# A norm pass on ScalarE, a quantiser step on GpSimd, and another order of groups in the last pair of heads

## The diff under test

Three things change. The last pass of both norms (`ln0b`, `ln1b`: subtract the mean, multiply by the inverse root) moves from VectorE to ScalarE, as `scale * x + bias`; GpSimd makes the bias, minus mean times inverse root, in two operations on one column each behind the inverse root. The quantiser's sixth step (`max` with 1, times a constant) moves from VectorE to GpSimd, so the quantiser goes VectorE, GpSimd, VectorE ahead of its last two steps; this holds for both quantisers of the feed-forward and for that of the weights at the start. And the last pair takes its groups in the order 0, 4, 1, 5, 2, 6, 3, 7 instead of 4, 0, 5, 1, 6, 2, 7, 3, with the tables of buffers and of runs made from the whole sequence. The estimated durations follow, and so the order of all steps in `lay_out`.

```diff
-QSTEPS = 8
-ORDER = [4, 0, 5, 1, 6, 2, 7, 3]
+QSTEPS = 7
+ORDERS_OF_PAIRS = [[4, 0, 5, 1, 6, 2, 7, 3]] * LAST + [[0, 4, 1, 5, 2, 6, 3, 7]]
+LAST_ORDER = ORDERS_OF_PAIRS[LAST]
+SEQUENCE = [(p, g) for p in range(PAIRS) for g in ORDERS_OF_PAIRS[p]]
+BUFFER = {0: 0, 1: 1, 2: 0, 3: 1, 4: 2, 5: 3, 6: 2, 7: 3}
...
-        steps[("ln0a", x)] = Step(v, 1060, [("add", LAST, g)] + old("sum", 3), 6)
-        steps[("rs0", x)] = Step(pl, 300, [("ln0a", x)], 0)
-        steps[("ln0b", x)] = Step(v, 900, [("rs0", x)], 6)
+        steps[("ln0a", x)] = Step(v, 1060, [("add", LAST, g)], 6)
+        steps[("rs0", x)] = Step(pl, 450, [("ln0a", x)], 0)
+        steps[("ln0b", x)] = Step(a, 550, [("rs0", x)] + old("sum", 3), 3)
...
-            steps[("q1", x, s)] = Step(v, big[s], [last] + (old("fin1", 1) if s == 1 else old("q1", 1, QSTEPS - 1)), 4)
+            after = [last] + (old("fin1", 1) if s == 1 else old("q1", 1, QSTEPS - 1))
+            if s == 5:
+                steps[("e1", x)] = Step(pl, 870, [last], 0)
+                after.append(("e1", x))
+            steps[("q1", x, s)] = Step(v, big[s], after, 4)
             last = ("q1", x, s)
-        steps[("fin1", x)] = Step(pl, 2700, [last], 0)
+        steps[("fin1", x)] = Step(pl, 1450, [last], 0)
...
-        steps[("ln1b", x)] = Step(v, 760, [("rs1", x)], 5)
+        steps[("ln1b", x)] = Step(a, 550, [("rs1", x)], 3)
...
             def rsqrt(w, x, g):
                 pool.wait_ge(var_ready[w], x + 1)
                 pool.tensor_tensor(rstd[w][:, g, :], veps[w][:, g, :], neg_half[:, :],
-                                   ALU.pow).then_inc(rstd_ready[w], 1)
+                                   ALU.pow).then_inc(root_ready[w], 1)
+                pool.wait_ge(root_ready[w], x + 1)
+                for t in range(GT):
+                    ins = pool.tensor_scalar(nbias[w][:, g, t:t + 1], mv[w][:, g, t, 0:1], rstd[w][:, g, t:t + 1], -1.0,
+                                             ALU.mult, ALU.mult)
+                ins.then_inc(rstd_ready[w], 1)
+
+            def magic_numbers(w, q, b):
+
+                pool.wait_ge(power_ready[w], q + 1)
+                pool.tensor_scalar(b, b, 1.0, HALF_MAGIC, ALU.max, ALU.mult).then_inc(magic_ready[w], 1)
...
+            def norm_apply(w, x, g):
...
+                for t in range(GT):
+                    ins = act.activation(dst[:, t, :], src[:, t, :], ACT.Identity, bias=nbias[w][:, g, t:t + 1],
+                                         scale=rstd[w][:, g, t:t + 1])
+                ins.then_inc(normed[w], 1)
...
                 elif st == 4:
-                    ins = dve.tensor_scalar(b.bitcast(U32), a.bitcast(U32), EXPONENT, None, ALU.bitwise_and)
-                elif st == 5:
-                    ins = dve.tensor_scalar(b, b, 1.0, HALF_MAGIC, ALU.max, ALU.mult)
-                elif st == 6:
+                    dve.tensor_scalar(b.bitcast(U32), a.bitcast(U32), EXPONENT, None,
+                                      ALU.bitwise_and).then_inc(power_ready[w], 1)
+                    return
+                elif st == 5:
+                    dve.wait_ge(magic_ready[w], q + 1)
                     ins = dve.tensor_tensor(a, a, b, ALU.add)
...
-                for t in range(GT):
-                    ins = dve.tensor_scalar(dst[:, t, :], src[:, t, :], mv[w][:, g, t, 0:1],
-                                            rstd[w][:, g, t:t + 1], ALU.subtract, ALU.mult)
-                ins.then_inc(normed[w], 1)
```

More of the change, by code:

```diff
@@ L36 @@
 BELOW_ONE = 1.0 - 2.0 ** -23
-QSTEPS = 8
-ORDER = [4, 0, 5, 1, 6, 2, 7, 3]
+QSTEPS = 7
+ORDERS_OF_PAIRS = [[4, 0, 5, 1, 6, 2, 7, 3]] * LAST + [[0, 4, 1, 5, 2, 6, 3, 7]]
+LAST_ORDER = ORDERS_OF_PAIRS[LAST]
+SEQUENCE = [(p, g) for p in range(PAIRS) for g in ORDERS_OF_PAIRS[p]]
+PLACE = {pg: n for n, pg in enumerate(SEQUENCE)}
 PROJECTIONS = [("q", 0), ("k", 0), ("q", 1), ("k", 1)]
 MAX_RUN = 6
+BUFFER = {0: 0, 1: 1, 2: 0, 3: 1, 4: 2, 5: 3, 6: 2, 7: 3}
 def n_chunks(g):
@@ L73, in turned_cols @@
     return 2 * GQ if j <= GT * g else GQ
[L76 to L81, removed]
+RUN_KEYS = [(p, g, k) for p, g in SEQUENCE for k in range(len(runs(g)))]
+RUN_NUMBER = {key: n for n, key in enumerate(RUN_KEYS)}
 @dataclass
@@ L100, in feed_forward_steps @@
     v, a, pl, pe = ("DVE",), ("ACT",), ("POOL",), ("PE",)
-    big = [877, 179, 424, 908, 526, 642, 1046, 962]
-    small = [414, 175, 248, 440, 533, 603, 507, 508]
-    for x, g in enumerate(ORDER):
+    big = [877, 179, 424, 908, 526, 1046, 962]
+    small = [414, 175, 248, 440, 533, 507, 508]
+    for x, g in enumerate(LAST_ORDER):
         def old(name, d, *rest):
             return [(name, x - d) + rest] if x >= d else []
-        steps[("ln0a", x)] = Step(v, 1060, [("add", LAST, g)] + old("sum", 3), 6)
-        steps[("rs0", x)] = Step(pl, 300, [("ln0a", x)], 0)
-        steps[("ln0b", x)] = Step(v, 900, [("rs0", x)], 6)
+        steps[("ln0a", x)] = Step(v, 1060, [("add", LAST, g)], 6)
+        steps[("rs0", x)] = Step(pl, 450, [("ln0a", x)], 0)
+        steps[("ln0b", x)] = Step(a, 550, [("rs0", x)] + old("sum", 3), 3)
         last = ("ln0b", x)
         for s in range(QSTEPS):
-            steps[("q0", x, s)] = Step(v, small[s], [last] + (old("fin0", 1) if s == 1 else old("q0", 1, QSTEPS - 1)), 6)
+            after = [last] + (old("fin0", 1) if s == 1 else old("q0", 1, QSTEPS - 1))
+            if s == 5:
+                steps[("e0", x)] = Step(pl, 400, [last], 0)
+                after.append(("e0", x))
+            steps[("q0", x, s)] = Step(v, small[s], after, 6)
             last = ("q0", x, s)
-        steps[("fin0", x)] = Step(pl, 1000, [last] + old("turn0", 1), 0)
+        steps[("fin0", x)] = Step(pl, 600, [last] + old("turn0", 1), 0)
         steps[("turn0", x)] = Step(pe, 300, [("fin0", x)] + old("up", 2, 1), 0, (("tc0", x),), "full")
@@ L130, in feed_forward_steps @@
         steps[("down", x)] = Step(pe, 700, [("tc1", x, 0), ("tc1", x, 1)], 0, (("sum", x),), "full")
-        steps[("sum", x)] = Step(v, 420, [("down", x)], 0)
+        steps[("sum", x)] = Step(v, 420, [("down", x)] + old("ln1b", 2), 0)
         steps[("ln1a", x)] = Step(v, 1060, [("sum", x)], 5)
-        steps[("rs1", x)] = Step(pl, 300, [("ln1a", x)], 0)
-        steps[("ln1b", x)] = Step(v, 760, [("rs1", x)], 5)
+        steps[("rs1", x)] = Step(pl, 450, [("ln1a", x)], 0)
+        steps[("ln1b", x)] = Step(a, 550, [("rs1", x)], 3)
 def both(*it):
@@ L141, in group_before, with run_before @@
 def group_before(p, g):
[L143 to L150, removed]
+    for q, b in reversed(SEQUENCE[:PLACE[(p, g)]]):
+        if BUFFER[b] == BUFFER[g]:
+            return q, b
+    return None
+def run_before(key):
+    n = RUN_NUMBER[key] - BUFFERS
+    return RUN_KEYS[n] if n >= 0 else None
 def attention_steps(steps):
@@ L170, in attention_steps @@
                 steps[("vcopy", p, s, h)] = Step(either, 560, [("V", p, s)], 1)
-        for g in ORDER:
+        for g in ORDERS_OF_PAIRS[p]:
             nc = n_chunks(g)
@@ L202, in attention_steps @@
                 last_scale = it
-        for x, g in enumerate(ORDER):
+        for g in ORDERS_OF_PAIRS[p]:
             for k in range(len(runs(g))):
-                number = p * RUNS + RUN_NUMBER[(g, k)]
                 for u, js in enumerate(turns(g, k)):
                     after = follow(last_t) + [("scale", p, g, js[-1] // 4)]
-                    if run_before(number):
-                        after.append(("M",) + run_before(number))
+                    if run_before((p, g, k)):
+                        after.append(("M",) + run_before((p, g, k)))
                     it = (p, g, k, u)
@@ L218, in attention_steps @@
                     after += [c_ for s in range(2) for c_ in both("vcopy", p, s)]
[L219 to L224, removed]
+                    place = PLACE[(p, g)]
+                    if place >= 1:
+                        after.append(("ycopy",) + SEQUENCE[place - 1])
+                    if place >= 2:
+                        after.append(("O",) + SEQUENCE[place - 2])
                 steps[("M", p, g, k)] = Step(("PE",), 432 * len(runs(g)[k]), after, 1, mode="column")
@@ L389, in block_kernel @@
         veps = [sb(f"veps{w}", [P, NG, GT]) for w in range(2)]
+        nbias = [sb(f"nbias{w}", [P, NG, GT]) for w in range(2)]
         rstd = [sb(f"rstd{w}", [P, NG, GT]) for w in range(2)]
@@ L419, in block_kernel @@
         var_ready = [sem(f"var_ready{w}") for w in range(2)]
+        root_ready = [sem(f"root_ready{w}") for w in range(2)]
+        power_ready = [sem(f"power_ready{w}") for w in range(3)]
+        magic_ready = [sem(f"magic_ready{w}") for w in range(3)]
         rstd_ready = [sem(f"rstd_ready{w}") for w in range(2)]
@@ L450, in turned_of @@
         def turned_of(p, g, k):
-            return turned[(p * RUNS + RUN_NUMBER[(g, k)]) % BUFFERS]
+            return turned[RUN_NUMBER[(p, g, k)] % BUFFERS]
         def copy_out(e, copy, it):
@@ L470, in copy_out, with norm_source @@
```

(59 more changed lines are left out.)

## The program it belongs to

```python
def _L0_attn_ref(x, w_kv_down, w_kv_up, w_q, w_out):      # x: (1, 2048, 128), 16 heads of 64
    kv = (x @ w_kv_down) @ w_kv_up
    k, v = kv[..., :HD], kv[..., HD:]                      # HD = 1024
    q = x @ w_q
    att = softmax(where(causal, q k^T * 64 ** -0.5, -inf)) # per head
    return (att @ v) @ w_out

def fp4_quant_dequant(x):                                  # blocks of 16 along the last dim
    scale = max(max(abs(block)) / 6.0, 1e-12)
    return nearest(abs(block / scale), [0, .5, 1, 1.5, 2, 3, 4, 6]) * sign * scale

def _L0_ffn_ref(x, w_gate, w_up, w_down):                  # 128 -> 352 -> 128
    h = silu(fp4_linear(x, w_gate)) * fp4_linear(x, w_up)  # fp4_linear quantises x and w
    return fp4_linear(h, w_down)

x = layernorm(x + _L0_attn_ref(x, ...))
x = layernorm(x + _L0_ffn_ref(x, ...))
```

## The kernel as it stood

| | before |
|---|---|
| median of 3 runs | 985.86 us (985.84 to 988.14) |
| profiled execution: time / span of the trace | 989.87 / 988.0 us |
| busy in the span: PE, DVE, ACT, POOL | 881.1, 732.0, 634.4, 419.7 us |
| 850 to 875 us: busy PE, DVE, ACT, POOL | 21.96, 23.19, 15.70, 19.60 us of 25 |
| 900 to 925 us: the same, granted PE clock | 12.65, 17.15, 3.19, 3.38 us of 25, 0.68 |
| 925 to 950 us: the same, granted PE clock | 11.98, 19.94, 3.80, 6.37 us of 25, 0.66 |

### Profiler output for the unedited kernel

How to read it: one execution, slowest core, us unless ns; L and a number is a source line. 1 busy time by engine, 2 the same in 40 slices (tenths; PEclk the granted TensorE clock), 3 DMA queues, 4 the chain that set the end, 5 groups by cost and what they waited for, 6 DMA issues and landing times.

```text
span 988.0 us, 23806 instructions
## 1 busy us (share of the span) xinstructions
PE 881.1 (89%) x9345; PEld 564.6 (57%) x9345; DVE 732.0 (74%) x1624; ACT 634.4 (64%) x1803; POOL 419.7 (42%) x687
## 2 busy tenths in 40 slices
PE   6799999999999999999989999999999998894634
PEld 4466566556665566557655665656555665562423
DVE  3867777886787677866877777767786699997684
ACT  4857666776677677766776767766786678740111
POOL 1165454444354434563455343534355346532121
PEclk9989999999999999999999999999999999996676
DMA  3000000000000000000000000000000000000000
GB/s 85 4 2 2 6 2 7 2 1 7 7 2 2 6 8 1 2 7 5 4 2 1 8 7 2 1 7 7 1 2 2 4 2 1 3 7 11 6 11 11
DMA packets 10108, 6.36 MB, mean 6 GB/s; under 512 B 784, under 2 KB 10000, under 8 KB 10000
## 3 DMA queue, kind: packets, MB, share of 16 engines
q1 hardware_dynamic: 9088, 4.31, 1.6%
q10 hardware_dynamic: 912, 0.54, 0.2%
HBM read 3.75 MB, written 1.05 MB: 5 GB/s over the span
## 4 chain that ended last, share of the span: by engine, by line
PE 76%; DVE 14%; issue 4%; ACT 3%; POOL 2%; DMA 1%; POOLq 0%; DVEq 0%; SPq 0%
PE y_ps L889 23%; PE bank L845 22%; PE bank L870 13%; PE bank L823 6%; DVE negmax L665 5%; PE bank L832 3%; PE bank L902 3%; ACT probs L591 2%; PE bank L952 2%; DVE turned L658 2%; PE bank L970 2%; POOL probs L543 1%; POOL x_lat L553 1%; DVE amax L706 1%; DVE ffn L714 1%
## 5 line engine op out<-in xcount | busy, mean ns | idle before, releaser
L543 POOL TENSOR_SCALAR probs<-probs,scales 128x512 f32<-128x512 f32 (+3 forms) x640 | 387.7, 630 | 431.2 <-DVE scales L694 430.9
L591 ACT ACTIVATE probs<-bank,negmax 128x512 f32<-128x512 f32 (+3 forms) x640 | 393.1, 630 | 28.9 <-DVE negmax L665 24.0
L665 DVE TENSOR_REDUCE negmax<-bank 128x1 f32<-128x512 f32 (+3 forms) x640 | 352.8, 601 | 56.5 <-PE bank L845 46.1
L845 PE MATMUL bank<-kT,qT 64*128 64x512 f32 (+3 forms) x1280 | 306.6, 560 | 12.2 <-ACT probs L591 6.7
L889 PE MATMUL y_ps<-turned,v 128*64 128x256 f32 (+1 forms) x2304 | 259.9, 372 | 1.8 <-ACT turned L577 0.5
L577 ACT COPY turned<-bank 128x512 f32<-128x512 f32 (+1 forms) x287 | 158.4, 565 | 141.0 <-PE bank L870 139.9
L870 PEld LDWEIGHTS bank<-ident,probs 64*128 64x128 f32 x4352 | 169.0, 140 | 125.5 <-issue 113.0
L658 DVE COPY turned<-bank 128x512 f32<-128x512 f32 (+1 forms) x289 | 186.2, 657 | 72.0 <-PE bank L870 71.0
L889 PEld LDWEIGHTS y_ps<-turned,v 128*64 128x64 f32 x2304 | 159.2, 137 | 96.0 <-issue 25.7
L870 PE MATMUL bank<-ident,probs 64*128 64x64 f32 x4352 | 190.1, 227 | 26.7 <-issue 18.1
L591 ACT ACTIVATION_READ_ACCUMULATOR probs<-bank,negmax 128x1 f32 x640 | 134.4, 210 | 0.0
(11 more groups left out here) (93 smaller groups left out, 569.3 us busy)
## 6 DMA issues: line engine op xcount, KB each, us to landing
resid<-in_L_attn_x_dram SPq DMA_DIRECT2D x2, 512.0 KB, 5.4
out_dram<-ffn SPq DMA_DIRECT2D x8, 128.0 KB, 1.8
w_qp<-in_L_attn_w_q_dram SPq DMA_DIRECT2D x8, 64.0 KB, 1.9
w_kp<-in_L_attn_w_kv_up_dram SPq DMA_DIRECT2D x8, 64.0 KB, 2.0
w_vp<-in_L_attn_w_kv_up_dram SPq DMA_DIRECT2D x8, 64.0 KB, 2.1
w_op<-in_L_attn_w_out_dram SPq DMA_DIRECT2D x8, 64.0 KB, 1.8
probs<-in_L_ffn_w_down_dram ACTq DMA_DIRECT2D x1, 176.0 KB, 5.8
probs<-in_L_ffn_w_gate_dram ACTq DMA_DIRECT2D x1, 128.0 KB, 4.0
```

Source lines behind the costliest of these rows:

```text
L543: pool.tensor_scalar(row, row, scales[:, g, t, h, c:c + 1], 1.0, ALU.mult, ALU.mult).then_inc(rows_scaled, 1)
L591: act.activation(probs_of[g][:, t, h, a:a + m], banks[bank_of(use, h)][:, 0:m], ACT.Exp, bias=negmax[:, g, t, h, c:c + 1], scale=1.0, accu ...
L665: dve.tensor_reduce(negmax[:, g, t, h, c:c + 1], banks[bank_of(use, h)][:, 0:m], AX.X, ALU.max, negate=True).then_inc(max_ready, 1)
L845: ins = pe.matmul(into[h][:, 0:m], qT[rows, i * P:(i + 1) * P], kT[rows, a:a + m], start=True, stop=not end)
```

## On the chip

The kernel needs nearly the same time, 0.3% less.

The changed kernel takes 985.11 us (median of 18 runs, 982.66 to 988.1) beside 988.33 us for the kernel before in the same runs (985.84 to 991.62): a ratio of 0.997, with a 95% interval of 0.9957 to 0.9983. It is about 3 us faster, where 10 were forecast. The profiled executions differ by 2.0 us (spans of 986.0 and 988.0).

A forecast was written before the change was run, and what follows sets the result against it. Attention bounds until about 880 us, then the feed-forward tail with VectorE busiest but unsaturated. 12.2 us off VectorE, less 3.5 for crossings, less 1 for the norm, plus 2 for order: about 10, so 976 us, 8 in 10 between 965 and 988.

The forecast's parts named there:

- the quantiser's crossings to GpSimd: Feed-forward after attention: step goes to GpSimd and back, 0.5 us longer per group's chain, about 3.5 us for seven groups.
- the norm's hop: Norms: two small GpSimd operations and a hop, mostly hidden, costing about 1 us at the very end.
- The step that failed: Quantiser's moved step: 704 columns about 0.87 us on GpSimd against 0.54 on VectorE, handovers 0.1 us each.
- The other terms of the sum: Tail and last pair: norms' last passes (4.5 and 3.1 us) off VectorE, less 1 for the hop, plus 2 for order.
- The step on the new order: Last pair: short groups finish earlier while attention ends as before, a gain of 2 us.
- The step on the norm: Tail: last passes of 4.5 and 3.1 us leave VectorE; ScalarE has room, about 0.27 us per half pass.
- The strongest way to the other side: Feed-forward latency chain: freed VectorE time becomes waiting, crossings add 0.5 to 0.8 us a group, attention's maxima delayed: 991 us; slower 0.16.

The follow-up runs named there:

- two immediates: Changed kernel with the quantiser's GpSimd step as two multiplications by constants, maximum replaced by multiplying with 1; measured once: 974.91 us, beside 986.48.

## Afterwards

### Why the prediction was wrong

The direction was right and the size was not: 10 us were forecast, 985.86 to 976, and about 3 came (985.11 beside 988.33 us, ratio 0.997). The sum was 12.2 us that leave VectorE (4.6 of the quantiser's step, 7.6 of the norms' last passes), less 3.5 for the quantiser's crossings to GpSimd, less 1 for the norm's hop, plus 2 for the new order.

The step that failed is the price of the moved quantiser operation. The prediction said that "704 columns are about 0.87 us against 0.54 on VectorE", scaled by columns from GpSimd's row scaling, which multiplies twice and takes 630 ns in the mean; that mean mixes shapes and was read as the price of 512 columns, which was a small error beside the other. The moved operation is a maximum and a multiplication, and that took 2.60 us for 704 columns and 1.07 for 256. In the chain that ended last, the crossing took 2.58 us and about 0.1 us of handovers where VectorE had needed 0.54, so a group's chain grew by 2.1 us and not by 0.5; the crossing of the first quantiser, on 256 columns, was not counted. The program's own table of durations, from which the orders are laid out, made the same mistake, with 870 ns.

That this is the main cause of the missing gain is shown by runs that kept every engine's order. With the maximum left out and the constant in a column, the step took 0.89 us and the kernel 971.06 us against 986.71 of the kernel before, ratio 0.9844 (0.9811 to 0.9877). With only the maximum replaced by a multiplication, the step took 0.82 us and the kernel 974.91 us in one run. With the whole operation, the maximum too, run on VectorE at its place, the kernel took 976.75 us against 986.48, ratio 0.9888 (0.9857 to 0.9918). Set against the 3.2 us that the change gained, the dear step costs some 6.5 us more than the same step left on VectorE, and some 12 us more than the price that was assumed. The prediction had put this move at a gain of 1.1 us, 4.6 less 3.5; it was a loss of 6.5, and that difference of 7.6 us is about the whole shortfall, 10 forecast less 3 measured. At the assumed price the gain would have been 15.7 us, so the sum of 10 would have been too small rather than too large. The other terms of the sum, 8.6 us together, stand near the 9.7 us measured with the step on VectorE, but that is agreement in the total alone: the norm's share and the order's were not measured singly, and the reasoning on the order was wrong, as told below. The granted clock does not explain the differences: in executions with the same mean clock of 0.967 the change took 984.31 us, the column form 975.21 and the step on VectorE 974.56 and 977.41.

The loss lies in two places. In the feed-forward a group's chain goes through 2.58 us of GpSimd in the middle of the quantiser; VectorE fills most of the gap with other groups' work, as the prediction had allowed. And in the last pair GpSimd's queue also holds attention's row scaling. There two quantiser's steps held it up for 3.6 us, so that the next row scalings began 8.5 us after those ahead, beside 6.2 us with the step in the cheap column form and 6.0 with the step on VectorE. The last pair, from its values to the last projection, ran 126.0 us in the change, 121.3 with the column form and 121.5 with the step on VectorE, and what is left behind it 77.2, 74.2 and 75.4 us. So 7.6 us of the column form's gain and 6.3 us of that on VectorE are traced. The rest lies ahead of the last pair in the profiled executions, where they scatter by some us, and isn't traced.

The step on the new order, "attention ends as before" with 2 us of gain, failed in its mechanism. Attention's last projection started at 908.80 us instead of 889.33, and the work left behind it fell from 98.7 to 77.2 us. With the old order put back it started at 889.66 us, 96.1 us were left, and the kernel took 988.98 us, ratio 1.0013 (0.9996 to 1.003). So with the new order the last pair is 18 us longer and the rest 19 us shorter. The change gains some 4 us on the kernel with the old order, which is not against the 2 us forecast; but what the order is worth alone isn't settled, as that run also laid out anew all steps from the last pair on.

The step on the norm was half right. The last passes did leave VectorE, but the bias operations and the hop, which the prediction called "mostly hidden" at a cost of 1 us, were not hidden: the bias operations alone are 5.2% of the chain that ended last from 860 to 986 us, 6.6 us. A half pass took 0.485 us on ScalarE where 0.27 was assumed, a bias operation took 0.34 us on GpSimd for one column, and ScalarE stood idle for 24.1 us from 880 us on until GpSimd had made the bias, with copies that TensorE's down projection needs standing behind it in its order. With the norm back on VectorE and the orders laid out anew the kernel took 996.19 us against 986.71 before: no gain came back, but as all orders differ too, the move's own worth stays open.

The strongest way to the other side, in which the freed VectorE time only turns into longer waits before the sum, did not come: that wait fell from 18.5 to 14.0 us. But two of its parts came, larger or at another place: the crossing added 2.1 us a group where it had 0.5 to 0.8, and GpSimd's queue held up attention, at the row scaling.

An undone part can mislead. With the quantiser's step back on VectorE and all orders laid out anew from the table the kernel took 995.78 us; the same operations on every engine in the change's orders took 976.75. The 19 us between them come from the orders of the last pair and what follows, as those ahead of it are the same.

The weights' quantiser at the start, which the prediction left out, gained a GpSimd step of 2.78 us too. TensorE waited 1.67 us for what follows from it, and its first values start at 24.26 us in the change, 23.27 before and 23.52 with the cheap column form. In the profiled execution of the change the loss then grew: from 24 to 28 us the granted clock was 0.57, the first values took 5.44 us instead of 3.81, and the second pair's values started at 153.32 us, beside 149.81 before. The kernels with the norm put back and with the old order, which have the same step, kept a granted clock of 1.00 there and reached the second pair's values at 150.16 and 150.96 us; with the step on VectorE that was 151.51 us. So a cost of about 1 us is the most that these rows bear out, and in one execution a lower clock came on top of it.

### What to carry to other kernels

Price an operation that moves to another engine by a row with the same arithmetic on that engine, not by one with the same shape: here the maximum made a GpSimd pass three times as long as two multiplications. Where the order of all engines is laid out from a table of durations, undo a part with the orders held fixed, or the layout's own effect, 19 us here, drowns what is to be measured. On an engine whose queue also serves the critical stage, slow work can cost twice: here 2.1 us a group in the chain that was moved, and some 2.3 us for attention's row scaling that stood behind it.

### What the runs showed of the hardware

GpSimd's price per column depends on the operation. From 256 to 704 columns the maximum with a multiplication grew from 1.07 to 2.60 us, 3.4 ns a column, and the two multiplications from 0.40 to 0.82 us, 0.9 ns a column (differences divided by 448). The Trainium skill, "GPSIMD Engine Reference", section 4.1, says of elementwise work on GpSimd, the maximum among it, that operations with one input are roughly line-rate. The two multiplications, 0.82 us for 704 columns beside 0.57 us for the maximum and the multiplication on VectorE, may pass for that. The maximum on GpSimd, 2.60 us, does not, so here the measurement decides. Why the maximum is slow no run here shows.

One addition of two 704-column tiles on VectorE, 0.89 us elsewhere, took 5.93 us in the changed kernel while GpSimd worked through 20 row scalings in a row. The timeline (start, length):

```profile
852.82 12.13 POOL L560 TENSOR_SCALAR probs<-probs,scales 128x512 f32<-128x512 f32 x20
...
853.31 0.22 DVE L741 TENSOR_TENSOR scales<-factor,inverse 128x8 f32<-128x8 f32 x1
...
859.75 5.93 DVE L772 TENSOR_TENSOR ffn<-ffn 128x704 f32<-128x704 f32 x1
```

The scalings end at 864.95 us and the addition at 865.68, so it ended about one ordinary duration after them. The Trainium skill, "SBUF — State Buffer", section "SBUF: two separate sides", says that VectorE, when it reads two inputs from SBUF, and GpSimd lock a shared pair of ports, and that the later one blocks fully. The trace agrees that one waits for the other, save that the addition waited for the rest of the series of scalings and not for one, while a product of two 8-column tiles (853.31) got through in 0.22 us. The same addition took 3.14 us with the step in the column form, 4.26 us with the step on VectorE and 4.37 us with two immediates, and in each it ended 0.7 us after a like series of 20 scalings (857.99 and 858.73, 860.45 and 861.19, 858.11 and 858.85 us). So the stall is in all four kernels, and its end follows the end of the series. In the change it stands on the chain that ended last:

```profile
859.83 5.87 DVE ffn L772
```

In the kernel before and in the one with the old order no such addition of 704 columns took over 0.9 us. So the stall came with the change's orders of steps, and what it costs the kernel no run shows.
